# Zero-padded matmul operands cut to their real rows: 64 and 3 in place of 128

## The chip, the cores and the metric

One Trainium2 chip (trn2), one core. The metric is the device time of one execution in microseconds (us), median of several runs.

## The reference, cut to what matters

Two transformer-like layers on x (2 x 512 tokens, 256 channels), each a cross attention (16 heads) over a context and a feed-forward part with experts. The change touches three products of the feed-forward parts:

```python
# layer 0: one of 8 experts for each token (H = 512, C = 256)
h = einsum('nc,ech->neh', x, W1) + b1        # the chosen expert's row
h = gelu(h)
o = einsum('nh,ehc->nec', h, W2) + b2        # + b2: the bias of the chosen expert
o = o * scores
...
# layer 1: a shared expert for all tokens and 2 of 7 routed experts for each (I = 704, H = 256)
def _expert(h, g, u, d):
    return einsum('...i,hi->...h', silu(h @ g.T) * (h @ u.T), d)
out = _expert(x, sg, su, sd)
for e in range(7):
    out = out + w[..., e:e + 1] * _expert(x, rg[e], ru[e], rd[e])
```

The inner width 704 is 5 x 128 + 64.

## The kernel before, in words

The five engines run their own programs and meet at semaphores: PE (TensorE) in `*_pe`, VectorE in `*_dve`, ScalarE in `*_act`, GpSimd in `*_pool`, and SyncE, which only issues DMAs, in `*_sp`. Each engine takes its instructions in the order in which they are written. A matmul in float32 is carried out as two matmul instructions, each with its own weight load; one in bfloat16 as one.

**Order of the work.** Start, attention of layer 0 (`pe_step(0, s)`), the first expert stage (`ffn0_pe`, about 152 to 230 us), attention of layer 1 (`pe_step(1, s)`, to about 355 us), the shared expert (`shared_pe`, to 422 us), and the routed experts (`tiles1`, to the end).

**Attention** works by strips of 32 partitions: the scores (`pe_scores`, L716) and the weights (`pe_weights`, L727) contract over 32 rows that start at partition 32 * (i % 4), the outputs (`pe_outputs`, L744) use 128 rows and 32 output columns, and between them stand transposes (L734, L752, L290) and projections (L301, L321) of the full 128 x 128. The profile writes this form as rows*columns: 32*128, 128*32, 128*128. In `pe_first(0)` two of the scores alternate with one `queries_second` (L301): i = 0, 1, then L301, i = 2, 3, L301, and so on.

**First expert stage** (`ffn0_pe`): 16 tiles of 128 tokens. For each: two transposes (L1461), 16 instructions of the up matmul (L1473), then for the tile before it `down`: four float32 matmuls over 128 rows (eight L1484) and one bfloat16 matmul (L1486) that adds the bias. That one multiplies a 128 x 128 matrix of ones (`onesb`) with `BS`, which holds the bias of each expert in rows 0 to 2 (its three bfloat16 parts) and zeros in rows 3 to 127. The zeros come from a memset on GpSimd (L511), the rows by a DMA (L523). `beside(i)` puts transposes and projections of other stages between two tiles.

**Shared expert** (`shared_pe`): 12 chunks, 6 for each half of the tokens. Chunk n makes the up product (L1596) and then the down product of chunk n - 1 (`shared_down`, L1607, four matmuls of 256 columns). Chunks 5 and 11 hold the last 64 inner rows; `HS` and the weights are used with all 128 rows there, and the weights' rows 64 to 127 are zeros that the host appended (L2482 to L2485).

**Routed experts** (`tiles1`): 19 tiles of 128 rows in this input, numbered r. PE's order for each: gate product (`pe_up1`, eight L1672), transposes of the tile before (six L1685), transposes of the next tile's rows (two L2316), up product (eight L1672), down product of the tile before (`pe_down1`, twelve L1697: 6 chunks of 128 inner rows, the sixth with 64 real rows). ScalarE applies the SiLU (L1705), VectorE multiplies (L1724), both copy the transposed h to `HT`; rows 64 to 127 of its sixth chunk are set to zero once (L2381). ScalarE scales the output (L2345) and GpSimd adds it to the result by an indirect DMA (L2401), the first of which waits until the two stores of X to `out` (L2348, L2354) have landed.

**Weights of layer 1** (`load1`): for each of the eight experts (0 is the shared one) one DMA for gate and up and one for down (768 rows of 1 KB), both counted on the semaphore `w_e`, on which PE waits for 32 (L1613, L2326). SyncE issues experts 0 to 3 after the first expert stage and 4 and 5 after the attention; ScalarE issues 6 and 7 at the start of the routed stage, ahead of its first SiLU.

Of the kernel before, what the change touches and what calls it, by code (L numbers as in the profile page):

```python
# [57 lines left out]
def build(nc, A, out):  # L58
# [70 lines left out]
    bsp = W[0:8, a0 + 14592:a0 + 14976].bitcast(BF16).rearrange("p (s n) -> p s n", s=3)  # L129
    BSZ = W[:, 16384:17408]  # L130
    BS = W[:, 16384:17408].bitcast(BF16)
    b1r = W[0:32, 15360:15488]
# [183 lines left out]
    def half(bank, j):  # L316
        return PS[:, bank, (j % 2) * 256:(j % 2 + 1) * 256]
# [110 lines left out]
    def load1(q, e):  # L428

        gu, d = (A["sguT"], A["sdT"]) if e == 0 else (A["rguT"][e - 1], A["rdT"][e - 1])  # L430
        o = e * SLOT
        up = W[:, o:o + 4 * F1].rearrange("p (k n) -> p k n", k=2)
        dn = W[:, o + 4 * F1:o + SLOT].rearrange("p (k n) -> p k n", n=D)
        q.dma_start(up, gu.rearrange("(k p) n -> p k n", p=128)).then_inc(sem(f"w_{e}"), 16)
        q.dma_start(dn, d.rearrange("(k p) n -> p k n", p=128)).then_inc(sem(f"w_{e}"), 16)

# [57 lines left out]
    def pool_start():  # L494
# [15 lines left out]
        pool.memset(iota_j[:, 0:1], -1.0).then_inc(c, 1)  # L510
        pool.memset(BSZ, 0.0).then_inc(sem("bs_zero"), 1)  # L511
        pool.wait_ge(sem("small"), 16)
# [8 lines left out]
        pool.wait_ge(sem("bd"), 16)  # L521
        pool.wait_ge(sem("bs_zero"), 1)
        pool.dma_start(BS[0:3, :], bd.rearrange("s e n -> s (e n)")).then_inc(sem("bs"), 16)  # L523
        pool.memset(RB[1], 0.0).then_inc(sem("pads"), 1)
# [929 lines left out]
    def ffn0_pe(tiles, beside, mid=lambda i: None):  # L1454
# [22 lines left out]
        def down(i):  # L1477
# [7 lines left out]
            o = (i % E0) * D  # L1485
            pe.matmul(PS[:, bk, 0:D], onesb[:, :], BS[:, o:o + D], start=False, stop=True).then_inc(sem("down"), 1)  # L1486

# [112 lines left out]
    def shared_down(n):  # L1600
        b, j = n // NJ1, n % NJ1
        o = 4 * F1 + j * D
        pe.wait_ge(sem("mul"), n + 1)
        if b and j == 0:
            pe.wait_ge(sem("added"), 2)
        for t in range(4):
            m = pe.matmul(half(4 + t // 2, t), HS[:, n % 2, t * 128:(t + 1) * 128], W[:, o:o + D],  # L1607
                          start=(j == 0 and t % 2 == 0), stop=(j == NJ1 - 1), skip_group_check=True)
        m.then_inc(sem("down1"), 1)

    def shared_pe(beside):

        pe.wait_ge(*at(1, "w_0", 32))  # L1613
        for n in range(CHUNKS):
            shared_up(n)
            if n:
                shared_down(n - 1)
            beside(n)
# [71 lines left out]
    def pe_down1(r, slot):  # L1690
# [4 lines left out]
        for j in range(NJ1):  # L1695
            o = 4 * F1 + j * D
            m = pe.matmul(PS[:, 6, 0:D], HT[:, r % 2, j, :], W[:, bass.ds(slot * SLOT + o, D)],  # L1697
                          start=(j == 0), stop=(j == NJ1 - 1))
# [610 lines left out]
    def tiles1(n):  # L2309
        def pe_way():  # L2310
# [11 lines left out]
            for r in range(n):  # L2322
                slot = pe.value_load(tei[0:1, r:r + 1], min_val=0, max_val=E1 - 1) + 1
                pe.wait_ge(sem("xs1_ready"), r + 1)
                if r < E1:
                    pe.wait_ge(*at(1, f"w_{r + 1}", 32))  # L2326
                pe_up1(r, 0, slot)
# [34 lines left out]
        def dve_way():  # L2362
# [17 lines left out]
            take_slots(0)  # L2380
            dve.memset(HT[64:128, :, 5, :], 0.0).then_inc(*v.up())  # L2381
            for h in range(2):
# [76 lines left out]
def laid_out(i, np):  # L2459
# [21 lines left out]
    a["sguT"] = np.concatenate([sg[:, :whole], su[:, :whole], sg[:, whole:], su[:, whole:]], 1)  # L2481
    padding = NJ1 * 128 - F1  # L2482
    a["sdT"] = c(np.pad(i["L1_ffn_sd"].T, ((0, padding), (0, 0))))
    a["rguT"] = np.concatenate([i["L1_ffn_rg"].transpose(0, 2, 1), i["L1_ffn_ru"].transpose(0, 2, 1)], 2)
    a["rdT"] = c(np.pad(i["L1_ffn_rd"].transpose(0, 2, 1), ((0, 0), (0, padding), (0, 0))))  # L2485
    a["cols"] = column_constants(i, np)
# [16 lines left out]
```

## Time and profile before

| | |
|---|---|
| time, median of 3 runs | 589.46 us (586.01 to 592.86) |
| the profiled execution's own time | 586.01 us |
| its span, first to last instruction | 584.8 us |
| PE busy | 535.2 us, 92% (2865 matmul instructions) |
| VectorE, ScalarE, GpSimd busy | 259.2, 208.3, 85.5 us |
| mean granted clock of TensorE | 0.957 |
| moved by DMAs | 54.70 MB |

PE is the matmul side of TensorE, PEld its weight loads, DVE is VectorE, ACT ScalarE, POOL GpSimd, SPq the DMA issues of SyncE. A matmul's busy time overlaps its successor's, so the pace is read from starts, not from durations. In "2" of the page the span is cut into 40 equal slices; PEclk is the clock that TensorE was granted, in tenths.

### The profile page before, as it was taken

The numbers are of one execution on the slowest core, as the hardware profiler recorded it, in microseconds if no ns is written. First come the engines' busy times: TensorE is split into PE (matmuls) and PEld (weight loads), VectorE is DVE, ScalarE is ACT, GpSimd is POOL, SyncE is SP. The second block draws the span as 40 slices with busy tenths as digits, with TensorE's granted clock in tenths as the row PEclk, the third lists the DMA queues.
The fourth block names the chain that finished last, engine by engine and source line by source line (L and its number), as shares of the span: only waits on it lengthen the run. The fifth ranks groups of instructions, "written<-read, shape, count | busy, mean of one in ns | idle before, by whom it ended". The sixth has DMA issues, their size and how long they took to land.

```text
span 584.8 us, 8024 instructions
## 1 busy us (share of the span) xinstructions
PE 535.2 (92%) x2865; PEld 360.8 (62%) x2867; DVE 259.2 (44%) x767; ACT 208.3 (36%) x393; POOL 85.5 (15%) x125
## 2 busy tenths in 40 slices
PE   1998999889989998898699989999999999999995
PEld 1455455554878997665344434665677777777773
DVE  4476777563247273673555633243322222222120
ACT  2445444443347653154434472231121222122221
POOL 2300600022102200100000000007302122211222
PEclk9999999998999999669788897999999999999999
DMA  8400006993113220690000006102582222122212
GB/s 299 156 1 0 1 2 225 367 361 124 35 36 108 87 69 27 237 389 23 2 1 0 2 0 250 56 1 91 159 319 37 30 35 37 27 38 28 37 18 25
DMA packets 39167, 54.70 MB, mean 94 GB/s; under 512 B 3213, under 2 KB 32845, under 8 KB 39120
## 3 DMA queue, kind: packets, MB, share of 16 engines
q1 hardware_dynamic: 29840, 40.46, 20.5%
q0 software_dynamic: 4336, 6.75, 6.0%
q10 hardware_dynamic: 4944, 6.89, 3.5%
q8 instruction: 26, 0.43, 0.3%
q14 instruction: 21, 0.17, 0.1%
HBM read 39.58 MB, written 14.51 MB: 92 GB/s over the span
## 4 chain that ended last, share of the span: by engine, by line
PE 80%; DVE 6%; ACT 5%; DMA 3%; POOL 3%; issue 2%; SPq 0%; POOLq 0%; DVEq 0%; ACTq 0%
PE PS L1672 15%; PE PS L716 9%; PE PS L727 9%; PE PS L1697 8%; PE PS L744 6%; PE PS L1473 4%; PE PS L1484 4%; PE PS L301 4%; PE PS L321 4%; PE PS L1596 4%; POOL scratch_rows L1436 2%; PE PS L1685 2%; PE PS L1607 2%; PE PS L734 2%; PE PS L290 2%
## 5 line engine op out<-in xcount | busy, mean ns | idle before, releaser
L880 DVE TENSOR_REDUCE W<-PS 128x2 f32<-128x512 f32 x128 | 84.9, 687 | 65.6 <-PE PS L716 64.8
L716 PE MATMUL PS<-W 32*128 32x256 f32 x512 | 97.9, 433 | 7.5 <-ACT W L578 6.0
L727 PE MATMUL PS<-W 32*128 32x512 f32 x256 | 94.6, 669 | 2.0 <-ACT W L972 1.3
L1672 PE MATMUL PS<-W,PR 128*128 x304 | 96.0, 459 | 0.0
L716 PEld LDWEIGHTS PS<-W 32*128 32x128 f32 x512 | 64.3, 202 | 40.1 <-issue 19.1
L1672 PEld LDWEIGHTS PS<-W,PR 128*128 128x128 f32 x304 | 56.3, 190 | 25.3
L1697 PE MATMUL PS<-W,PR 128*128 x228 | 52.4, 379 | 0.7 <-DVE PR L1718 0.7
L2401 POOL DMA_INDIRECT out<-PR,slots x19 | 29.5, 1555 | 137.3 <-ACT PR L2345 110.2
L1697 PEld LDWEIGHTS PS<-W,PR 128*128 128x128 f32 x228 | 43.2, 190 | 9.7 <-issue 1.0
L972 ACT ACTIVATE PR<-PS 128x512 f32<-128x512 f32 x64 | 35.0, 599 | 20.9 <-PE PS L727 20.7
L972 ACT ACTIVATE W<-PS 128x512 f32<-128x512 f32 x64 | 34.9, 598 | 19.8 <-PE PS L727 19.8
L1596 PE MATMUL PS<-XT,W 128*128 128x512 f32 x88 | 41.3, 611 | 0.0
L727 PEld LDWEIGHTS PS<-W 32*128 32x128 f32 x256 | 30.5, 192 | 15.2 <-ACT W L972 6.4
L1717 DVE COPY PR<-PS 128x128 f32<-128x128 f32 x19 | 5.5, 292 | 76.8 <-PE PS L1685 76.8
L2345 ACT ACTIVATE PR<-PS,slots 128x256 f32<-128x256 f32 x19 | 9.0, 473 | 85.6 <-PE PS L1697 82.4
L1724 DVE TENSOR_TENSOR VR<-VR,PS 128x704 f32<-128x704 f32 x19 | 16.9, 887 | 34.0 <-PE PS L1672 34.0
L976 ACT ACTIVATE W<-PS 128x512 f32<-128x512 f32 x16 | 9.6, 597 | 62.1 <-PE PS L744 62.1
L1473 PE MATMUL PS<-PR,W 128*128 128x128 f32 x256 | 31.2, 275 | 0.0
L1484 PE MATMUL PS<-W,PR 128*128 128x256 f32 x128 | 30.4, 381 | 0.0
L1473 PEld LDWEIGHTS PS<-PR,W 128*128 128x128 f32 x256 | 29.9, 192 | 0.1
L1705 ACT ACTIVATE VR<-PS 128x704 f32<-128x704 f32 x19 | 14.4, 757 | 41.6 <-PE PS L1672 41.6
L1596 PEld LDWEIGHTS PS<-XT,W 128*128 128x128 f32 x88 | 16.8, 196 | 18.0 <-issue 17.7
(264 smaller groups left out, 685.1 us busy)
## 6 DMA issues: line engine op xcount, KB each, us to landing
W<-in_L_ffn_W SPq DMA_DIRECT2D x16, 512.0 KB, 9.9
W<-in_rguT SPq DMA_DIRECT2D x5, 1408.0 KB, 10.9
W<-in_rdT SPq DMA_DIRECT2D x5, 768.0 KB, 12.5
W<-in_mask SPq DMA_DIRECT2D x3, 1024.0 KB, 13.9
scratch_rows<-W SPq DMA_DIRECT2D x1, 2860.0 KB, 14.8
W<-in_rguT ACTq DMA_DIRECT2D x2, 1408.0 KB, 11.6
VR<-scratch_rows SPq DMA_DIRECT2D x19, 130.0 KB, 2.1
scratch_x<-W SPq DMA_DIRECT2D x1, 2048.0 KB, 14.2
```

The source lines that it names most:

```text
L301: m = pe.matmul(PS[:, bank, :], WH[:, wi, k, 128 * g:128 * (g + 1)], src[:, k, :], start=(k == 0), stop=(k == 1))
L716: m = pe.matmul(PS[:, u % 3, q * FK:(q + 1) * FK], QT[r:r + 32, g, c:c + 128], KT[r:r + 32, g, b * FK:(b + 1) * FK], start=True, stop=True)
L727: pe.matmul(PS[:, 3 + u % 3, :], KT[r:r + 32, g, b * FK + kb * 128:b * FK + (kb + 1) * 128], QT[r:r + 32, g, 512 * b:512 * (b + 1)], start ...
L744: m = pe.matmul(PS[32 * j:32 * j + 32, 6, :], VV[:, 2 * b + kb, h * VW:h * VW + 32], PX[s % 2][:, 4 * kb + j, :], start=(kb == 0), stop=(k ...
L880: dve.tensor_reduce(NM[:, s % 2, q:q + 2, c], PS[:, u % 3, :].rearrange("p (q n) -> p q n", q=2), AX, ALU.max).then_inc(sem("m_free"), 1)
L972: act.activation(PX[s % 2][:, i, :], PS[:, 3 + u % 3, :], ACT.Exp).then_inc(sem("e_free"), 1)
L1473: m = pe.matmul(PS[:, i % 2, j * 128:(j + 1) * 128], W[:, o:o + 128], XS0[:, i % 2, k, :], start=(k == 0), stop=(k == 1))
L1484: pe.matmul(PS[:, bk, 0:D], HT0[:, i % 2, j, :], W[:, o:o + D], start=(j == 0), stop=False)
L1596: m = pe.matmul(PS[:, 2 * (n % 2) + w, :], W[:, k * 2 * F1 + o:k * 2 * F1 + o + 128], XT[:, k, 512 * b:512 * b + 512], start=(k == 0), sto ...
L1672: m = pe.matmul(PS[:, b0 + hf, 0:352], XS[:, r % 2, k, :], W[:, bass.ds(slot * SLOT + o, 352)], start=(k == 0), stop=(k == 1))
L1697: m = pe.matmul(PS[:, 6, 0:D], HT[:, r % 2, j, :], W[:, bass.ds(slot * SLOT + o, D)], start=(j == 0), stop=(j == NJ1 - 1))
L2401: ins = pool.indirect_dma_start(out, off, YO[:, r % 2, :], None, compute_op=ALU.add)
```

## The change

It cuts three operands to the rows that hold data, and drops what filled the rest.

- The bias matmul of the first expert stage contracts over 3 rows (`onesb[0:3]`, `BS` of 3 partitions); the memset of `BS` and the semaphore that ordered it are gone.
- The last down chunk of the shared and of the routed experts contracts over 64 rows; the memset of `HT` is gone, and the host no longer appends zero rows.
- The down weights come by two DMAs for each expert, one of 5 x 128 rows and one of 64 rows, so PE waits for 48 on `w_e`.

```diff
--- before.py
+++ after.py
@@ -127,8 +127,7 @@
     mt = [W[:, 6400:6656], W[:, 6656:6912]]
     bsf = W[0:8, a0 + 14336:a0 + 14592]
     bsp = W[0:8, a0 + 14592:a0 + 14976].bitcast(BF16).rearrange("p (s n) -> p s n", s=3)
-    BSZ = W[:, 16384:17408]
-    BS = W[:, 16384:17408].bitcast(BF16)
+    BS = W[0:3, 16384:17408].bitcast(BF16)
     b1r = W[0:32, 15360:15488]
 
     ident = sb("ident", [128, 128], F32)
@@ -432,7 +431,8 @@
         up = W[:, o:o + 4 * F1].rearrange("p (k n) -> p k n", k=2)
         dn = W[:, o + 4 * F1:o + SLOT].rearrange("p (k n) -> p k n", n=D)
         q.dma_start(up, gu.rearrange("(k p) n -> p k n", p=128)).then_inc(sem(f"w_{e}"), 16)
-        q.dma_start(dn, d.rearrange("(k p) n -> p k n", p=128)).then_inc(sem(f"w_{e}"), 16)
+        q.dma_start(dn[:, 0:5, :], d[0:640, :].rearrange("(k p) n -> p k n", p=128)).then_inc(sem(f"w_{e}"), 16)
+        q.dma_start(dn[0:64, 5, :], d[640:704, :]).then_inc(sem(f"w_{e}"), 16)
 
 
 
@@ -508,7 +508,6 @@
         pool.memset(NM[:, :, :, :], 0.0).then_inc(c, 1)
         pool.wait_ge(c, CONSTS - 1)
         pool.memset(iota_j[:, 0:1], -1.0).then_inc(c, 1)
-        pool.memset(BSZ, 0.0).then_inc(sem("bs_zero"), 1)
         pool.wait_ge(sem("small"), 16)
         pool.tensor_copy(bsp[:, 0, :], bsf).then_inc(sem("bias_parts"), 1)
         for s in range(2):
@@ -519,8 +518,7 @@
         pool.wait_ge(sem("bias_parts"), 5)
         pool.dma_start(bd.rearrange("s e n -> e s n"), bsp).then_inc(sem("bd"), 16)
         pool.wait_ge(sem("bd"), 16)
-        pool.wait_ge(sem("bs_zero"), 1)
-        pool.dma_start(BS[0:3, :], bd.rearrange("s e n -> s (e n)")).then_inc(sem("bs"), 16)
+        pool.dma_start(BS, bd.rearrange("s e n -> s (e n)")).then_inc(sem("bs"), 16)
         pool.memset(RB[1], 0.0).then_inc(sem("pads"), 1)
         pool.wait_ge(sem("pads"), 1)
         pool.iota(RB[1][:, 0, R_TOKEN:R_TOKEN + 1].bitcast(I32), pattern=[[0, 1]], base=NB * S, channel_multiplier=1
@@ -1483,7 +1481,7 @@
                 o = expert(i) + 2 * F0 + j * D
                 pe.matmul(PS[:, bk, 0:D], HT0[:, i % 2, j, :], W[:, o:o + D], start=(j == 0), stop=False)
             o = (i % E0) * D
-            pe.matmul(PS[:, bk, 0:D], onesb[:, :], BS[:, o:o + D], start=False, stop=True).then_inc(sem("down"), 1)
+            pe.matmul(PS[:, bk, 0:D], onesb[0:3, :], BS[:, o:o + D], start=False, stop=True).then_inc(sem("down"), 1)
 
         first, last = tiles[0], tiles[-1]
         turn_x(first)
@@ -1599,18 +1597,18 @@
 
     def shared_down(n):
         b, j = n // NJ1, n % NJ1
-        o = 4 * F1 + j * D
+        r, o = ROWS1[j], 4 * F1 + j * D
         pe.wait_ge(sem("mul"), n + 1)
         if b and j == 0:
             pe.wait_ge(sem("added"), 2)
         for t in range(4):
-            m = pe.matmul(half(4 + t // 2, t), HS[:, n % 2, t * 128:(t + 1) * 128], W[:, o:o + D],
+            m = pe.matmul(half(4 + t // 2, t), HS[0:r, n % 2, t * 128:(t + 1) * 128], W[0:r, o:o + D],
                           start=(j == 0 and t % 2 == 0), stop=(j == NJ1 - 1), skip_group_check=True)
         m.then_inc(sem("down1"), 1)
 
     def shared_pe(beside):
 
-        pe.wait_ge(*at(1, "w_0", 32))
+        pe.wait_ge(*at(1, "w_0", 48))
         for n in range(CHUNKS):
             shared_up(n)
             if n:
@@ -1693,8 +1691,8 @@
         if r:
             pe.wait_ge(sem("y1_out"), r)
         for j in range(NJ1):
-            o = 4 * F1 + j * D
-            m = pe.matmul(PS[:, 6, 0:D], HT[:, r % 2, j, :], W[:, bass.ds(slot * SLOT + o, D)],
+            n, o = ROWS1[j], 4 * F1 + j * D
+            m = pe.matmul(PS[:, 6, 0:D], HT[0:n, r % 2, j, :], W[0:n, bass.ds(slot * SLOT + o, D)],
                           start=(j == 0), stop=(j == NJ1 - 1))
         m.then_inc(sem("down1"), 1)
 
@@ -2323,7 +2321,7 @@
                 slot = pe.value_load(tei[0:1, r:r + 1], min_val=0, max_val=E1 - 1) + 1
                 pe.wait_ge(sem("xs1_ready"), r + 1)
                 if r < E1:
-                    pe.wait_ge(*at(1, f"w_{r + 1}", 32))
+                    pe.wait_ge(*at(1, f"w_{r + 1}", 48))
                 pe_up1(r, 0, slot)
                 if r:
                     pe_turn_h1(r - 1)
@@ -2378,7 +2376,6 @@
 
             take_x(0)
             take_slots(0)
-            dve.memset(HT[64:128, :, 5, :], 0.0).then_inc(*v.up())
             for h in range(2):
                 shared_add(1, h)
             for r in range(n):
@@ -2479,10 +2476,9 @@
     sg, su = i["L1_ffn_sg"].T, i["L1_ffn_su"].T
     whole = F1 // 128 * 128
     a["sguT"] = np.concatenate([sg[:, :whole], su[:, :whole], sg[:, whole:], su[:, whole:]], 1)
-    padding = NJ1 * 128 - F1
-    a["sdT"] = c(np.pad(i["L1_ffn_sd"].T, ((0, padding), (0, 0))))
+    a["sdT"] = c(i["L1_ffn_sd"].T)
     a["rguT"] = np.concatenate([i["L1_ffn_rg"].transpose(0, 2, 1), i["L1_ffn_ru"].transpose(0, 2, 1)], 2)
-    a["rdT"] = c(np.pad(i["L1_ffn_rd"].transpose(0, 2, 1), ((0, 0), (0, padding), (0, 0))))
+    a["rdT"] = c(i["L1_ffn_rd"].transpose(0, 2, 1))
     a["cols"] = column_constants(i, np)
     return a
```

## Rows read from the trace of the kernel before

**Rows 1.** Page: granted clock by slice; shares of the chain that ended last.

```profile
PEclk9999999998999999669788897999999999999999
...
PE 80%; DVE 6%; ACT 5%; DMA 3%; POOL 3%; issue 2%; SPq 0%; POOLq 0%; DVEq 0%; ACTq 0%
```

**Rows 2.** Windows of two stages: us, busy time by engine, PEclk, DMA share, GB/s.

```profile
185.00:232.00 47.00, 44.92 (x307) 40.91 (x305) 23.32 (x89) 24.88 (x69) 3.86 (x4) 1.00 0.22 67
421.00:500.00 79.00, 79.00 (x345) 58.76 (x344) 22.37 (x73) 15.75 (x27) 12.49 (x8) 1.00 0.36 95
```

**Rows 3.** Timeline of POOL, 0 to 22 us: start, us, instruction, idle before it.

```profile
14.41 0.39 POOL L513 CAST W<-W 8x256 bf16<-8x256 f32 x1 [10.04 <-DMA W<-in_L_ffn_b]
```

**Rows 4.** Timeline of all engines, 419 to 432 us.

```profile
421.36 3.01 ACTq L435 DMA_DIRECT2D W<-in_rdT  x1
...
421.99 1.28 DVE L1648 TENSOR_TENSOR X<-X,PS 128x512 f32<-128x512 f32 x2 [0.48 <-PE PS L1607]
...
424.37 4.90 PE L1672 MATMUL PS<-W,PR 128*128 x16
424.41 0.76 ACT L1705 ACTIVATE VR<-PS 128x704 f32<-128x704 f32 x1 [5.33 <-PE PS L1672]
```

**Rows 5.** Timeline of PE, 137 to 153 us.

```profile
137.69 0.66 PE L752 MATMUL PS<-ident,W 128*128 128x128 f32 x4
138.19 1.89 PE L321 MATMUL PS<-WP,CT 128*128 128x256 f32 x8
140.01 1.13 PE L727 MATMUL PS<-W 32*128 32x512 f32 x4
141.07 1.99 PE L321 MATMUL PS<-WP,CT 128*128 128x256 f32 x8
142.99 1.13 PE L727 MATMUL PS<-W 32*128 32x512 f32 x4
...
149.06 0.60 PE L752 MATMUL PS<-ident,W 128*128 128x128 f32 x4
149.50 1.89 PE L321 MATMUL PS<-WP,CT 128*128 128x256 f32 x8
151.23 1.04 PE L290 MATMUL PS<-ident,W 128*128 128x128 f32 x8
```

**Rows 6.** Timeline of PE, 385 to 422 us.

```profile
398.68 1.97 PE L1607 MATMUL PS<-W,PR 128*128 128x256 f32 x8 [0.97 <-DVE X L1648]
...
410.80 3.60 PE L1596 MATMUL PS<-XT,W 128*128 128x512 f32 x8
414.23 1.89 PE L1607 MATMUL PS<-W,PR 128*128 128x256 f32 x8
...
419.78 0.44 PE L2316 MATMUL PS<-ident,VR 128*128 128x128 f32 x2 [0.22 <-DMA VR<-scratch_rows]
```

**Rows 7.** Groups by line and shape: busy us, mean ns, idle before.

```profile
L1685 PE MATMUL PS<-ident,VR 128*64 128x128 f32 x19 | 5.2, 273 | 0.0
```

**Rows 8.** Timeline of PE, 502 to 509 and 568 to 584 us.

```profile
502.90 0.82 PE L1685 MATMUL PS<-ident,VR 128*128 128x128 f32 x6
...
503.77 2.53 PE L1672 MATMUL PS<-W,PR 128*128 x8
...
574.11 0.82 PE L1685 MATMUL PS<-ident,VR 128*128 128x128 f32 x6
```

**Rows 9.** Timeline of PE, 160 to 165 and 177 to 185 us.

```profile
164.57 0.41 PE L1461 MATMUL PS<-ident,PR 128*128 128x128 f32 x2 [1.86 <-DVE PR L1526]
...
183.58 0.44 PE L1461 MATMUL PS<-ident,PR 128*128 128x128 f32 x2 [0.50 <-DMA PR<-scratch_x]
```

**Rows 10.** Timeline of PE, 34 to 48 us.

```profile
36.51 1.98 PE L301 MATMUL PS<-XT,W 128*128 128x512 f32 x4
...
39.49 1.98 PE L301 MATMUL PS<-XT,W 128*128 128x512 f32 x4
...
42.48 1.98 PE L301 MATMUL PS<-XT,W 128*128 128x512 f32 x4
```

## The prediction

> **What bounds the kernel now.** I read the page first: TensorE (PE) carries 80% of the chain that ended last, all else together a fifth [rows 1]. Then I read the time by stretches: in the first expert stage (185 to 232 us) PE is busy 44.9 of 47 us, in the routed stage (421 to 500 us) 79.0 of 79 us, both at a granted clock of 1.00 [rows 2]. There, what lengthens PE lengthens the kernel, and what another engine saves is lost. Last I looked in the timeline for PE's own waits: those near the changed matmuls are 1.86 and 0.50 us early in the first expert stage and 0.97 and 0.22 us in the shared expert [rows 6, 9]; only they can hide anything.
>
> **What leaves the other engines.** POOL's memset of BSZ stands before 10.04 us in which POOL waits for the biases' DMA [rows 3]: worth nothing, and without that wait it would only bring forward a load that PE first needs after 150 us. DVE's memset of HT stands before an add (L1648) for which DVE idles 0.48 us, waiting for PE's L1607 [rows 4]: nothing. The down weights shrink from 768 to 704 KB in eight loads, and each becomes two DMAs. SP issues six of the eight far ahead of their use and has nothing queued behind them but each other: nothing, if their landing stays hidden behind the attention. ACT issues the other two, and its first SiLU (L1705) stands behind the issues, at 424.41, right after the last of them, which took 3.01 us. The SiLU's result, at 425.17, is needed by the third group of eight L1672, halfway through the sixteen that start at 424.37 and take 4.9 us, so near 426.8: 1.6 us are free. Two more issues cost from 0 (the queue has less to move, and its transfers may be what holds the issue) to 6.0 us (two as long as that one), of which 4.4 us would show [rows 4]. I take 0: that long issue comes behind three others in a full queue, and the added transfer is a twelfth of its size.
>
> **What the shorter matmuls cost.** Their count stays: the sixth down chunk contracts over 64 rows in place of 128, the bias matmul over 3. The question is what a change of form does, since each short one stands between full ones. The timeline of PE around 140 us answers it for 32 rows, if each time is read from the start of a group to the start of the next [rows 5]:
> - Eight L321 with 128*128 neighbours on both sides: 149.50 to 151.23, 1.73 us.
> - Eight L321 entered from 128*128, left to 32*128: 138.19 to 140.01, 1.82 us. Leaving for another form costs 0.09 us.
> - Eight L321 entered from 32*128 and left to it: 141.07 to 142.99, 1.92 us. A group that has changed form loses another 0.10 us, on its own second step.
> - The short form pays as well: four L727 (two matmuls side by side on different strips, two steps each) take 140.01 to 141.07, 1.06 us, where two steps of 0.43 us would do; 0.43 is an eighth of the 3.43 us of eight L1596 of the same width, 410.80 to 414.23 [rows 6]. Again 0.20 us. The full and the short step are equal, so fewer rows save nothing.
> - Transposes pay less on their second step: four L752 take 0.50 us after a change (137.69 to 138.19) and 0.44 us without (149.06 to 149.50): 0.06 us.
>
> So an excursion into a short form of several instructions costs 0.20 us inside it and 0.19 us in its neighbours, 0.39 us. One of a single instruction costs 0.09 + 0.09 and the next group's second step: 0.24 us if transposes follow, 0.28 us if full matmuls do.
>
> The page TensorEngine Tiling (Array Packing) of the Trainium skill says, under Key Properties, that a change of the tiling mode, not of the tile alone, drains the engine. By that rule the change goes the wrong way, and its price here would be that of the rows above.
>
> None of the rows has a matmul of 64 or 3 rows. From above, a change costs the 0.20 us of the 32-row rows. From below it costs 0: the sixth L1685 of each tile is a 128*64 (19 of them), and the six L1685 and two L2316 around one run in 0.87 us (502.90 to 503.77), 0.109 us each, as if nothing had changed [rows 7, 8]. Below 0 nothing points: equal steps exclude a gain. I take the 32-row price for both, since rows that narrow the contraction are nearer than a transpose that narrows the output. Both ends stay in the range.
>
> The same page says, under Restrictions, that column tiling excludes transposes of FP32; by that the 128*64 rows would be no change of mode, and no evidence for a free one.
>
> **The sum.**
> - Routed experts, 19 tiles, each ending in two L1697 of 64 rows: seventeen are followed by full L1672, 17 x 0.39 = 6.6 us; the last but one by transposes (574.11) [rows 8], 0.35; the last by nothing, 0.19. Together 7.2 us, all on the path.
> - First expert stage, 16 bias matmuls (L1486). The first lies before 1.86 us of PE idle (164.57): hidden. The chain leaves PE at the end of the fourth (for ACT, SP and a DMA) and comes back at 183.58 after 0.50 us of idle: the fourth's exit and all of the fifth are hidden. The last has no group of this stage behind it. Left are 14 entries at 0.09 and 12 exits, ten to transposes (0.09 + 0.06) and two to full matmuls (0.19): 1.3 + 1.5 + 0.4 = 3.2 us [rows 5, 9].
> - Shared expert, two excursions of eight instructions: the first stands before 0.97 us in which PE waits for DVE (398.68) and is swallowed; without that cover 0.4 us more. The second comes right after PE's last wait (419.78) and costs 0.39 us [rows 6].
>
> 7.2 + 3.2 + 0.4 = 10.8 us. The profiled execution took 586.0 us (span 584.8), so the sum gives 596.8 us. It is the fastest of three runs whose median is 589.5; the same 10.8 us on the median is 600.3 us. What is late next is PE itself.
>
> **Rivals.**
> - A, free forms, not slower: PE changes form at no price where the short matmul starts at partition 0, inside the rows that its neighbours use, as at the 128*64 transposes. For it: those 19. Against: the L716 after each L301 start at partition 64, then 0, then 64 in program order, and the rounds take 2.98 and 2.99 us (36.51, 39.49, 42.48) [rows 10]: the place makes no difference. The point that decides is the step between the two short L1697: 0.22 us means A. Price 0: 589.5 us.
> - B, half a form is free, 3 rows are not: only the first expert stage pays, 3.2 us, 592.7 us. For it the 128*64 again; against, that those are transposes.
> - C, a new wait or a lower clock on top: ACT's two issues as long as the longest, 600.3 + 4.4 = 604.7 us; or the pauses let the clock fall, which stands at 6 tenths in two slices of the attention that follows the first expert stage, and at 9 in both expert stages [rows 1]; 5% lost over 160 us of routed work is 8 us, 608.3 us. Against: PE would still be busy but for some 0.4 us in each tile.
>
> **How the numbers follow.** Forecast 0.72, A 0.11, B 0.10, C 0.07. The time is the forecast's, 600.3 us; its own range is 595 to 605, as the runs of before differ by 6.9 us. B and A pull the low end to 592, C the high end to 606. About 1% (5.9 us) is what a measurement of this kernel can tell from no change. Slower by more: 19 of 20 forecast cases, all of C, a quarter of B, 0.78. Within 1%: the rest of these and nearly all of A, 0.20. Faster: 0.02.
>
> **What would show it.** Right: L1697 splits into two forms, 190 of 128*128 and 38 of 64*128; each routed tile is 0.39 us longer, with 0.32 us between its two short L1697 in place of 0.22; L1486 is a form of 32 or 3 rows, and its tile is 0.24 us longer; PE stays busy in the routed stage. Wrong: routed tiles of the same length (A, B), a PE wait on ACT near 427 us, or PEclk below 9 after 421 us (C). If only the leaving loss or only the second-step loss came, the sum would be about half, 5 us.

## The result, and the profile after

The changed kernel takes 596.70 us (median of 4 runs, 595.65 to 597.82), the kernel before 587.75 us beside it (4 runs). The ratio is 1.0151 (95%: 1.0104 to 1.0198), so 8.9 us slower, between 6.1 and 11.6 us. The forecast was 600.3 us (range 592 to 606) on a base of 589.5 us, a growth of 10.8 us.

First the page, as it was read before: granted clock by slice, and the shares of the chain that ended last.

```profile
PEclk9997999996999999659879898999999999999998
...
PE 85%; DVE 7%; ACT 4%; DMA 2%; issue 2%; POOL 0%; SPq 0%; DVEq 0%; POOLq 0%; ACTq 0%
```

PE still makes the chain. Two slices ahead of the first expert stage, the fourth and the tenth, stand at 7 and 6 tenths of the clock, where those of before stood at 9 and 8 [rows 1]; this comes back below. Then the same two stages by windows, moved by the 7 and 10 us by which this execution reaches them later: us, busy time and count of PE, PEld, DVE, ACT, POOL, PEclk, DMA share, GB/s.

```profile
192.00:239.00 47.00, 47.00 (x308) 40.48 (x308) 24.22 (x93) 24.46 (x67) 3.86 (x4) 1.00 0.21 65
431.00:510.00 79.00, 79.00 (x331) 54.73 (x330) 20.66 (x66) 15.75 (x27) 12.49 (x8) 1.00 0.37 93
```

PE is at least as full as before (the first window of before takes in the pause at the end of its stage, this one doesn't) and its clock is as high, yet in the routed stage it gets through 331 matmul instructions in 79 us where it got through 345 [rows 2]. PE waits for nobody; each round of its work has become longer. Groups by line and shape (busy us, mean ns of one, idle before) name the new shape of the routed stage; L1484 (3*128, 16 of them) and L1605 (64*128, 16) are the other two:

```profile
L1695 PE MATMUL PS<-W,PR 128*128 x190 | 44.2, 380 | 0.7 <-DVE PR L1716 0.7
L1695 PE MATMUL PS<-W,PR 64*128 x38 | 13.2, 428 | 0.0
```

The price shows where starts are read. Here is PE's timeline (start, us, instruction) through one routed tile of the changed kernel, from the last two down matmuls of the tile before. L1695 is the down product (L1697 before), L1670 gate and up (L1672), L1683 and L2314 the transposes (L1685, L2316).

```profile
444.67 0.70 PE L1695 MATMUL PS<-W,PR 64*128 x2
445.30 2.63 PE L1670 MATMUL PS<-W,PR 128*128 x8
447.77 0.82 PE L1683 MATMUL PS<-ident,VR 128*128 128x128 f32 x6
...
448.64 2.53 PE L1670 MATMUL PS<-W,PR 128*128 x8
451.01 2.95 PE L1695 MATMUL PS<-W,PR 128*128 x12
453.89 2.63 PE L1670 MATMUL PS<-W,PR 128*128 x8
456.36 0.82 PE L1683 MATMUL PS<-ident,VR 128*128 128x128 f32 x6
```

The same stretch of the kernel before, with the start of its tile ahead:

```profile
437.31 0.82 PE L1685 MATMUL PS<-ident,VR 128*128 128x128 f32 x6
...
440.55 2.75 PE L1697 MATMUL PS<-W,PR 128*128 x12
443.14 2.53 PE L1672 MATMUL PS<-W,PR 128*128 x8
445.50 0.82 PE L1685 MATMUL PS<-ident,VR 128*128 128x128 f32 x6
```

The twelve down matmuls take 451.01 to 453.89, 2.88 us, where they took 2.59; the eight gate matmuls after them take 2.47 us, where they took 2.36. The eight L1670 ahead of the down product (448.64 to 451.01) take 2.37 us, as if nothing had changed. The two short ones take 444.67 to 445.30, 0.63 us, where two steps of 0.216 would be 0.43. The tile (447.77 to 456.36) is 8.59 us long, 0.39 more than the 8.20 of before (437.305 to 445.504).

The bias matmul in the first expert stage, after and then before:

```profile
211.17 1.89 PE L1482 MATMUL PS<-W,PR 128*128 128x256 f32 x8
213.00 0.28 PE L1484 MATMUL PS<-W,onesb 3*128 3x256 bf16 x1
213.21 0.65 PE L305 MATMUL PS<-ident,W 128*128 128x128 f32 x4
213.70 0.38 PE L1459 MATMUL PS<-ident,PR 128*128 128x128 f32 x2
```

```profile
202.32 1.89 PE L1484 MATMUL PS<-W,PR 128*128 128x256 f32 x8
204.05 0.27 PE L1486 MATMUL PS<-W,onesb 128*128 128x256 bf16 x1
204.16 0.60 PE L306 MATMUL PS<-ident,W 128*128 128x128 f32 x4
204.60 0.38 PE L1461 MATMUL PS<-ident,PR 128*128 128x128 f32 x2
```

Start to start: 1.83 for 1.73, 0.21 for 0.11, 0.49 for 0.44. That is 0.10 + 0.10 + 0.05 us, 0.25 in all, for a matmul that itself needs no more time than it did.

**By stages.** The starts of the first and the ends of the last instructions give each stage of the two profiled executions. Their spans, 584.8 and 601.6 us, are 16.8 us apart, more than the medians: the one is among the shortest of its kernel, the other lies about 6 us above its kernel's (a time is some 1.2 us longer than its span). So the stages must say which part of it is the change's:

| stage, us | before | after | growth | forecast |
|---|---|---|---|---|
| start to first bias matmul | 162.44 | 169.88 | 7.44 | 0 |
| first bias matmul to the end of the last | 67.49 | 70.59 | 3.10 | 3.2 |
| from there to the shared expert's first matmul | 124.73 | 125.36 | 0.63 | 0 |
| shared expert, to the first gate matmul | 67.13 | 65.92 | -1.21 | 0.4 |
| first gate matmul to last down matmul | 156.71 | 164.02 | 7.31 | 7.2 |

The growths of the first expert stage and of the routed stage are the forecast's. The routed stage repeats within 0.4 us in all profiled kernels with full rows (156.71 to 157.09 us); the first expert stage varies more, 67.49 to 68.33 us in the six with the full bias matmul, so its 3.10 us are good to some 0.8 us. In two other stages the clock is mixed in. The 7.44 us lie where the change touches none of PE's work, with the two low slices named above; from 130 to 160 us the granted clock is 0.77 where it was 0.94. Two experiments below bear on whether the change does that. The shared expert begins with eight matmuls of 512 columns that lasted 4.89 us before (from 354.66 us) and 3.70 us after (from 365.83 us), since the granted clock was still 0.74 there before and was 1.00 after; its growth can be read only around the changed matmuls.

These are in PE's timeline (L1605 is its down product, L1607 before):

```profile
408.65 1.97 PE L1605 MATMUL PS<-W,PR 128*128 128x256 f32 x8 [0.56 <-DVE X L1646]
...
429.39 0.44 PE L2314 MATMUL PS<-ident,VR 128*128 128x128 f32 x2
429.83 1.99 PE L1605 MATMUL PS<-W,PR 64*128 64x256 f32 x8
431.75 2.63 PE L1670 MATMUL PS<-W,PR 128*128 x8
434.23 0.38 PE L2314 MATMUL PS<-ident,VR 128*128 128x128 f32 x2
434.44 4.90 PE L1670 MATMUL PS<-W,PR 128*128 x16
```

The wait for DVE is 0.56 us where it was 0.97 [rows 6]: it swallowed 0.41 us, the first excursion. From the two transposes to the first gate matmul it is 2.36 us, before 419.78 to 421.79, 2.01 us; the 2.48 us of the eight gate matmuls were 2.36. So the second excursion took 0.35 + 0.12 = 0.47 us in place of 0.39. The excess lies between the two transposes and the first short matmul: 0.44 us (429.39 to 429.83) where it was 0.27 (419.78 to 420.06), 0.17 more where 0.09 was taken. It is not a price of this change of form, though. The same kernel in another execution (the change again, below) has 0.09 more there, 0.36 us:

```profile
423.45 0.44 PE L2314 MATMUL PS<-ident,VR 128*128 128x128 f32 x2
423.81 1.99 PE L1605 MATMUL PS<-W,PR 64*128 64x256 f32 x8
```

With 2.29 us from the transposes to the gate matmul (425.74) and 2.47 for the eight gate matmuls, it pays 0.28 + 0.11 = 0.39 us, the forecast's price. What held the 429.83 matmul for the rest, 0.08 us, no row names; at the same place full rows took 0.27 us in one kernel and 0.31 us in another (e3_rest).

ACT's timeline over its DMA issues answers the forecast's worst rival:

```profile
428.92 0.52 ACTq L433 DMA_DIRECT2D W<-in_rguT  x1
...
432.85 2.16 ACTq L435 DMA_DIRECT2D W<-in_rdT  x1
435.06 0.76 ACT L1703 ACTIVATE VR<-PS 128x704 f32<-128x704 f32 x1 [6.00 <-PE PS L1670]
```

From the first to the last there are six issues where there were four, and the longest, the last, is 2.16 us where it was 3.01 [rows 4]. The SiLU starts 0.62 us after the start of the sixteen L1670 (434.44); it started 0.04 us after theirs before. PE didn't notice (its sixteen from 434.44 take 4.90 us as before), as 1.6 us were free.

### The profile page after: what moved, and what is told of

Read it like the earlier page. It is cut to its first block, busy times and chain, and to the rows that moved or that the text cites. A ratio compares the mean times of both kernels' runs of the same rounds, so it can differ in the third digit from the quotient of the medians.

```text
span 601.6 us, 8029 instructions
## 1 busy us (share of the span) xinstructions
PE 554.9 (92%) x2865; PEld 362.5 (60%) x2867; DVE 259.3 (43%) x766; ACT 208.8 (35%) x393; POOL 84.6 (14%) x124
## 4 chain that ended last, share of the span: by engine, by line
PE 85%; DVE 7%; ACT 4%; DMA 2%; issue 2%; POOL 0%; SPq 0%; DVEq 0%; POOLq 0%; ACTq 0%
PE PS L1670 16%; PE PS L714 10%; PE PS L725 9%; PE PS L1695 8%; PE PS L742 6%; PE PS L1594 5%; PE PS L1471 4%; PE PS L1482 4%; PE PS L300 4%; PE PS L320 4%; PE PS L1605 3%; PE PS L1683 2%; PE PS L289 2%; PE PS L732 2%; DVE W L878 2%
## 5 line engine op out<-in xcount | busy, mean ns | idle before, releaser
L714 PE MATMUL PS<-W 32*128 32x256 f32 x512 | 100.1, 442 | 7.2 <-ACT W L576 5.3
L725 PE MATMUL PS<-W 32*128 32x512 f32 x256 | 98.3, 706 | 1.7 <-ACT W L970 1.3
L1670 PE MATMUL PS<-W,PR 128*128 x304 | 97.9, 466 | 0.0
L714 PEld LDWEIGHTS PS<-W 32*128 32x128 f32 x512 | 65.7, 207 | 41.0 <-issue 20.4
L1670 PEld LDWEIGHTS PS<-W,PR 128*128 128x128 f32 x304 | 54.9, 190 | 30.2 <-issue 6.0
L1695 PE MATMUL PS<-W,PR 128*128 x228 | 56.1, 388 | 0.7 <-DVE PR L1716 0.7
L1695 PEld LDWEIGHTS PS<-W,PR 128*128 128x128 f32 x228 | 41.7, 189 | 15.0 <-issue 7.3
L725 PEld LDWEIGHTS PS<-W 32*128 32x128 f32 x256 | 32.1, 201 | 14.2 <-ACT W L970 6.3
```

The costliest lines, as they stand in the source:

```text
L714: m = pe.matmul(PS[:, u % 3, q * FK:(q + 1) * FK], QT[r:r + 32, g, c:c + 128], KT[r:r + 32, g, b * FK:(b + 1) * FK], start=True, stop=True)
L725: pe.matmul(PS[:, 3 + u % 3, :], KT[r:r + 32, g, b * FK + kb * 128:b * FK + (kb + 1) * 128], QT[r:r + 32, g, 512 * b:512 * (b + 1)], start ...
L1670: m = pe.matmul(PS[:, b0 + hf, 0:352], XS[:, r % 2, k, :], W[:, bass.ds(slot * SLOT + o, 352)], start=(k == 0), stop=(k == 1))
L1695: m = pe.matmul(PS[:, 6, 0:D], HT[0:n, r % 2, j, :], W[0:n, bass.ds(slot * SLOT + o, D)], start=(j == 0), stop=(j == NJ1 - 1))
```

## The experiments

Ten kernels ran. Where a ratio is given, it is to the kernel before, run beside it.

**Each part alone.** The first kernel is the one before with the bias matmul cut to 3 rows, the second the one before with the sixth down chunks cut to 64 rows, the third the changed kernel with the matmuls left at 128 rows: the DMAs and the host's arrays are all that is left of the change in it. It keeps the zero rows of the shared expert's weights and the two memsets, so no kernel drops the memsets alone.

```diff
# e1_bias3
-            pe.matmul(PS[:, bk, 0:D], onesb[:, :], BS[:, o:o + D], start=False, stop=True).then_inc(sem("down"), 1)
+            pe.matmul(PS[:, bk, 0:D], onesb[0:3, :], BS[0:3, o:o + D], start=False, stop=True).then_inc(sem("down"), 1)
# e2_chunk64
...
+        r, o = ROWS1[j], 4 * F1 + j * D
...
-            m = pe.matmul(half(4 + t // 2, t), HS[:, n % 2, t * 128:(t + 1) * 128], W[:, o:o + D],
+            m = pe.matmul(half(4 + t // 2, t), HS[0:r, n % 2, t * 128:(t + 1) * 128], W[0:r, o:o + D],
...
+            n, o = ROWS1[j], 4 * F1 + j * D
-            m = pe.matmul(PS[:, 6, 0:D], HT[:, r % 2, j, :], W[:, bass.ds(slot * SLOT + o, D)],
+            m = pe.matmul(PS[:, 6, 0:D], HT[0:n, r % 2, j, :], W[0:n, bass.ds(slot * SLOT + o, D)],
# e3_rest
...
+        rest = 64 if e else 128
...
-        q.dma_start(dn, d.rearrange("(k p) n -> p k n", p=128)).then_inc(sem(f"w_{e}"), 16)
+        q.dma_start(dn[:, 0:5, :], d[0:640, :].rearrange("(k p) n -> p k n", p=128)).then_inc(sem(f"w_{e}"), 16)
+        q.dma_start(dn[0:rest, 5, :], d[640:640 + rest, :]).then_inc(sem(f"w_{e}"), 16)
```

> The kernel before with only the bias matmul cut to 3 rows; everything else, the memset included, as before. If changes of form are the cause: each of the 16 tiles of the first expert stage pays 0.09 us on the way in, 0.09 on the way out and 0.06 (transposes) or 0.10 (full matmuls) on the next group's second step, 3.1 us in that stage (first to last bias matmul 67.5 -> 70.6 us), nothing in the routed stage: 0.5% slower. If the other edits (DMAs, memsets) carried the loss: no change here at all.

> The kernel before with only the last down chunk of the shared and the routed experts contracted over 64 rows on TensorE; the padded weights, their single DMA and the memset stay. Changes of form: 7.2 us in the routed stage (first gate matmul to last down matmul 156.7 -> 164.0 us) and 0.4 us ahead of it, 1.3% slower. If the two DMAs for each expert or the freed rows carried the loss: 156.7 us as before.

> The changed kernel with every matmul at its full rows again: the down weights of the routed experts come without padding by two DMAs, while the shared expert's keep their padding rows and BS and HT keep their memsets. Changes of form: the stage lengths of before, 67.5 and 156.7 us within 0.3 us, ratio 1.000 +- 0.005. If the DMAs had a part: the routed stage longer than 156.7 us, or a wait of TensorE for ScalarE in its first tile.

| kernel | time, us | ratio (95%) | first expert stage | routed stage |
|---|---|---|---|---|
| before | 588.91 | | 67.49 | 156.71 |
| e1_bias3 | 589.81 | 1.0021 (0.9983 to 1.0059) | 72.03 | 156.74 |
| e2_chunk64 | 594.44 | 1.0122 (1.0066 to 1.0178) | 68.33 | 164.01 |
| e3_rest | 588.33 | 0.9973 (0.9927 to 1.0019) | 67.85 | 156.71 |

The two stages are those of the table above, from the profiled executions. The cut to 64 rows makes the whole of the routed stage's growth, 164.01 - 156.71 = 7.30 us, and nearly all of the time's. The DMAs and the arrays cost nothing that can be measured; they may save up to 0.7%. The cut to 3 rows shows the same steps as in the changed kernel: from one L1486 at 197.78 to the transposes at 197.99 it is 0.21 us, and 0.49 us on to the next group. Its first expert stage grew by 4.5 us, not by 3.1. The other 1.4 us come with a lower clock at the stage's start, which stands at half from 165.4 to 168.8 us, a loss of 1.7 us: eight down matmuls (L1484) last 2.70 us where others last 1.89, and the window that holds them (columns as above) has a clock of 0.77.

```profile
167.21 2.70 PE L1484 MATMUL PS<-W,PR 128*128 128x256 f32 x8
```

```profile
167.00:171.00 4.00, 4.00 (x20) 3.17 (x20) 0.00 (x0) 1.79 (x6) 0.00 (x0) 0.77 0.00 0
```

This dip stands within the first seven microseconds after the first bias matmul in three of the five profiled executions with a bias matmul of 3 rows (this one, e8_two_trips and the change again) and in none of the seven without. The wait for DVE ahead of it is no longer than in the kernel before, 1.76 us against 1.86 [rows 9]. Whether the change brings the dip or these executions happened to have it, no run settles; it never stood in the routed stage.

The ratio of this kernel is a miss by size, though: 3.2 us would be 1.0054, near the edge of the interval. What the first expert stage gains in length in the profile, the times show only in part.

**Where a change of form begins.** Here both cuts are made to 96 rows, to see whether any contraction shorter than 128 rows pays or only one that fits a half of them.

```diff
-            pe.matmul(PS[:, bk, 0:D], onesb[:, :], BS[:, o:o + D], start=False, stop=True).then_inc(sem("down"), 1)
+            pe.matmul(PS[:, bk, 0:D], onesb[0:96, :], BS[0:96, o:o + D], start=False, stop=True).then_inc(sem("down"), 1)
...
+    TAKEN1 = [128, 128, 128, 128, 128, 96]
...
-            o = 4 * F1 + j * D
-            m = pe.matmul(PS[:, 6, 0:D], HT[:, r % 2, j, :], W[:, bass.ds(slot * SLOT + o, D)],
+            n, o = TAKEN1[j], 4 * F1 + j * D
+            m = pe.matmul(PS[:, 6, 0:D], HT[0:n, r % 2, j, :], W[0:n, bass.ds(slot * SLOT + o, D)],
```

> The kernel before with the bias matmul and the last down chunks cut to 96 rows (of them real: 3 and 64, the rest zeros as before). If the cost lies in leaving the full form, and 96 rows still need the whole array: steps of 0.216 us throughout, stages of 67.5 and 156.7 us, ratio 1.000 +- 0.005. If any operand shorter than 128 rows costs: as the whole change, 10.8 us, 1.8% slower, with steps of 0.31 us around these matmuls.

588.98 us, ratio 1.0011 (0.9972 to 1.0050). By shape, and one tile of PE's timeline:

```profile
L1698 PE MATMUL PS<-W,PR 96*128 x38 | 11.3, 379 | 0.0
```

```profile
451.99 2.76 PE L1698 MATMUL PS<-W,PR 128*128 x12
454.59 2.53 PE L1673 MATMUL PS<-W,PR 128*128 x8
456.95 0.82 PE L1686 MATMUL PS<-ident,VR 128*128 128x128 f32 x6
```

The twelve take 2.60 us and the eight after them 2.36, the lengths of the kernel before; the routed stage is 156.88 us and the first expert stage 67.50. So 96 rows are as good as 128, and 64 are not. The same run bears on the 7.44 us ahead of the first bias matmul: here that matmul stands at 167.06 us, late as in the changed kernel (169.88), with no measurable change of the time. The late start is a matter of the clock in one execution.

**Half the columns.** The forecast had one form that seemed free, the transposes of 64 columns [rows 7, 8]. In this kernel a real matmul gets that form: the bias is added for the first 64 tokens of each tile alone, through 64 columns of weights, between two pairs of full matmuls (the bias of tokens 64 to 127 is left out).

```diff
...
+                if j == NJ0 - 1:
+                    c = (i % E0) * D
+                    pe.matmul(PS[0:64, bk, 0:D], onesb[:, 0:64], BS[:, c:c + D], start=False, stop=False, skip_group_check=True)
...
```

> The kernel before with its bias matmul over all 128 rows, but with 64 output columns of weights instead of 128 (tokens 64 to 127 of each tile go without the bias), placed ahead of the last down matmul of the tile. If narrowing the output to half changes the form as narrowing the rows does: 0.31 us to its start, 0.21 us from it to the next matmul and 0.32 us for the step after. If half a width of columns is free, as for the 128*64 transposes: 0.216, 0.109 and 0.216 us, and a first expert stage of 67.5 us.

```profile
199.61 1.46 PE L1487 MATMUL PS<-W,PR 128*128 128x256 f32 x6
201.00 0.30 PE L1486 MATMUL PS<-W,onesb 128*64 128x256 bf16 x1
201.23 0.70 PE L1487 MATMUL PS<-W,PR 128*128 128x256 f32 x2
201.76 0.60 PE L306 MATMUL PS<-ident,W 128*128 128x128 f32 x4
```

Six steps take 1.39 us where 6 x 0.216 = 1.30 would do (0.09 to leave); the short matmul's own step is 0.23 us, not the 0.11 of its full form (0.12); and the two after it take 0.53 us for 0.43 (0.10). A half-width matmul pays at both ends, like a half-height one, and the first expert stage is 71.40 us long. What is free is the transpose of that form, and the evidence for rivals A and B was an exception. The two differ in type as well, bfloat16 here and float32 in the transposes; no run separates that. Its one execution took 590.85 us beside 587.51.

**Whose is the second step?** The bias matmul of 3 rows is issued twice (so the bias is added twice). The distance of the two says what the step right after a change costs where the weight load is short.

```diff
-            pe.matmul(PS[:, bk, 0:D], onesb[:, :], BS[:, o:o + D], start=False, stop=True).then_inc(sem("down"), 1)
+            pe.matmul(PS[:, bk, 0:D], onesb[0:3, :], BS[0:3, o:o + D], start=False, stop=False)
+            pe.matmul(PS[:, bk, 0:D], onesb[0:3, :], BS[0:3, o:o + D], start=False, stop=True).then_inc(sem("down"), 1)
```

> The kernel before with the bias matmul of 3 rows issued twice in a row (the bias is added twice). It tells what the second step after a change is. If a fixed cost of the change (0.06 to 0.10 us whatever is loaded): the two start 0.17 to 0.21 us apart. If the step is lengthened by the weight load, which is not fetched ahead there (190 ns at float32 matmuls gives +0.10, 141 ns at transposes +0.06), then a load of 90 ns gives about 0.12 us, hardly more than the 0.109 us without a change.

```profile
201.98 0.28 PE L1486 MATMUL PS<-W,onesb 3*128 3x256 bf16 x1
202.10 0.27 PE L1487 MATMUL PS<-W,onesb 3*128 3x256 bf16 x1
202.30 0.66 PE L306 MATMUL PS<-ident,W 128*128 128x128 f32 x4
```

They are 0.12 us apart, 0.01 more than a full bias matmul and what follows it (204.05 to 204.16 above), where the second of two short float32 matmuls loses 0.10. So the second step is not dear by its form; what differs is the weight load. Three lengths of load, and what each added to the second step after a change: 190 ns (full float32 matmuls) 104 ns, 141 ns (transposes) 56 ns, 93 to 95 ns (the second bias matmul) 10 to 11 ns. Each is the load's length less some 85 ns, as if one load after each change were not fetched ahead of its matmul. Its one execution took 596.38 us beside 587.51.

The same loss stands where no form changes. In e3_rest, all at full rows, the first down matmul behind two transposes starts 0.03 us late (0.31 us for 0.27) at the end of the shared expert:

```profile
416.39 0.44 PE L2318 MATMUL PS<-ident,VR 128*128 128x128 f32 x2
416.70 1.99 PE L1609 MATMUL PS<-W,PR 128*128 128x256 f32 x8
```

Its eight take 1.83 us to the next start (418.53) for the usual 1.73, and the 0.10 us more lie on the second step (320 ns for 216). So the second step's loss belongs to an interrupted run of loads, which a change of form brings and a short hold-up can bring as well. That reading fits all of these; no run changed the load alone.

**Twice the changes.** From the changed kernel, the sixth chunk is cut into two halves of 128 columns and one of them moved between the third and the fourth chunk, so that each tile has two excursions. The second kernel does the same to the kernel before, at full rows.

```diff
-        for j in range(NJ1):
...
+        for j, c in ((0, None), (1, None), (2, None), (5, 0), (3, None), (4, None), (5, 128)):
+            n, o, w = ROWS1[j], 4 * F1 + j * D + (c or 0), D if c is None else 128
...
```

> The changed kernel with the short chunk of each routed tile split into two halves of 128 output columns, one behind the third chunk and one at the end of the tile, so that each tile has four changes of form in place of two; each matmul is twice as many instructions of half the length. Cost by change of form: another 0.39 us for each of 19 tiles, 7.4 us, routed stage 164.0 -> 171.4 us, less or more by what the split alone costs (its control). If the cost lay in the 64 rows themselves and not in the changes: 164.0 us as in the changed kernel.

> The control of the last: the kernel before, with the sixth chunk over all 128 rows, split into the same two halves of columns in the same two places. No change of form, so the routed stage should stay at 156.7 us, within 0.2 us (four steps of 0.11 us in place of two of 0.216). The split doubles the weight loads of that chunk: should they bind, up to 0.08 us a step more, 0.3 us a tile, 6 us in all.

The down product and what follows it in PE's timeline, with two excursions, and then at full rows:

```profile
453.52 3.35 PE L1695 MATMUL PS<-W,PR 128*128 x14
456.80 2.63 PE L1670 MATMUL PS<-W,PR 128*128 x8
```

```profile
440.76 2.77 PE L1697 MATMUL PS<-W,PR 128*128 x14
443.37 2.53 PE L1672 MATMUL PS<-W,PR 128*128 x8
```

3.28 us against 2.61 for the same fourteen matmuls. The routed stages are 171.64 and 157.09 us: 14.55 us for two excursions a tile where one cost 7.31. The price goes by the number of changes. It doesn't go by the number of short matmuls, of which there are twice as many here: in the shared expert eight of them make one excursion at the price of two (only the first of their eight starts is followed by a long step, 0.32 us, the next six by 0.216). The split by itself adds 0.38 us to the stage, more than the 0.2 us that were allowed for, and nothing that the time shows (ratio 0.9992, 0.9947 to 1.0037) where with short rows it costs 2.5% (603.51 us beside 587.51, ratio 1.0252, 1.0174 to 1.0331).

**The change again, and a use of the rule.** The first kernel is the changed one unaltered, to see which of its stages come out again. The second takes the kernel before and merges two groups of full projections (L321) in the attention that stood apart between strips of 32 rows, which saves two changes of form.

```diff
-            elif s == 7 and i in (3, 5):
+            elif s == 7 and i == 3:
...
-                for j in (i - 3, i - 2):
+                for j in range(4):
...
```

> The changed kernel once more, on another chip and in more runs, since the stages that hold its matmuls grew by 10.8 us in its trace and its median by 8.95 us only (ratio 1.015, 1.010 to 1.020). If the price is the 10.8 us of the stages: ratio 1.018 +- 0.005, and again 164.0 us from the first gate matmul to the last down matmul. If part of it is given back elsewhere in the kernel: 1.012 or less.

> The kernel before with two changes of form fewer: in the last step of layer 0's attention the two groups of eight L321 stand together instead of with four L727 between them. By the price of a change the stretch from the first L321 of these to the end of the attention's last L727 gets shorter by 0.39 us (4.84 -> 4.45 us from the first of those L321 at 138.19 to the pause after the L727 at 142.99), ratio 0.999, below what the clock's times can tell. If the order of these groups is paid by a wait elsewhere (the L727 that follow feed ScalarE later): no gain up to the first bias matmul.

The change again: 595.54 us, ratio 1.0156 (1.0096 to 1.0215), which is 9.2 us by the ratio and 7.0 us between the medians; routed stage 164.01 us. The ratio lies inside the range for the stages' 10.8 us (1.013 to 1.023) and above the 1.012 of time given back, so it decides little between them. The first bias matmul stands at 161.51 us, earlier than before the change. So the late start of the first profile was not the change's. The first expert stage is 72.02 us, with the low clock of e1_bias3 at its start.

The merged projections gave nothing: 589.12 us, ratio 1.0037 (0.9994 to 1.0079). PE's timeline, to be read against rows 5:

```profile
138.40 3.62 PE L321 MATMUL PS<-WP,CT 128*128 128x256 f32 x16
141.95 1.13 PE L727 MATMUL PS<-W 32*128 32x512 f32 x6
143.76 1.12 PE L727 MATMUL PS<-W 32*128 32x512 f32 x2 [0.67 <-ACT W L972]
145.66 3.44 PE L744 MATMUL PS<-W,VR 128*32 128x512 f32 x16 [0.78 <-ACT W L972]
```

The last of these in the kernel before:

```profile
145.38 1.92 PE L744 MATMUL PS<-W,VR 128*32 128x512 f32 x16 [1.26 <-ACT W L972]
```

The sixteen take 3.55 us, where two groups with a change took 1.82 and 1.92 us, 0.19 more. From the first L321 to the L744 it is 7.26 us, though, and 7.19 before (138.19 to 145.38): PE waits for ACT's L972 here, 1.26 us in one wait before and 0.67 + 0.78 now, so the saving went into the wait. (The stretch of 4.84 us that was expected to shrink doesn't stand in the trace: 138.19 to 142.99 is 4.80 us, and the pause begins only at the end of the L727, at 144.12.) L744 then lasted 3.44 us for 1.92, at a granted clock of 0.55 (145.6 to 149 us) where it was 1.00; whether that came from the waits or would have come anyway, one profile doesn't say. No kernel of these beats the one before.

## Why the prediction was right, and where it was off

- **PE sets the pace of both expert stages, so each added step shows.** Held: 47.00 of 47 and 79.00 of 79 us busy, and both stages grew by what was summed.
- **Price of an excursion.** Leaving was forecast at 0.09 us, the second step at 0.10 for full matmuls and 0.06 for transposes. The single steps: into the 64 rows 309 ns for 216, between the two short ones 320, out 306, and the second gate matmul 400 ns for 296. That is 0.09, 0.10, 0.09 and 0.10, the price that the 32-row strips show [rows 5]. The profile of before held the answer once it was read from start to start. The page TensorEngine Tiling (Array Packing) of the Trainium skill says under Key Properties that a change of tiling mode drains TensorE; the trace agrees in that each change costs, 0.09 us.
- **Sums.** First expert stage 3.10 us (3.2 forecast), routed stage 7.31 us, of which the 0.12 belong to the shared expert's last excursion (7.2), shared expert 0.35 + 0.12 (0.39, which the change again shows). In all 3.10 + 0.35 + 7.31 = 10.8 us, as summed. That it fits to a tenth is partly luck: the small misses cancel, the first expert stage varies by 0.8 us by itself, and in three other executions with 3 rows, those with the dip of the clock, it grew by 4.5 to 4.9 us.
- **Covers.** DVE's wait swallowed the first shared excursion, as said. The second one takes its 0.28 us inside the shared expert, and yet the stage grew by some 0.1 us: where the clock is full throughout, it is 65.83 to 66.03 us with full rows (e1_bias3, e3_rest, e4_rows96, e5_col64, e6_bias3_twice) and 65.92 to 66.06 with 64 (after, e8_two_trips, the change again). PE waits for the rows of the first routed tile there with the change and without it, and a part of the excursion was covered, which the forecast did not have. The extra DMA issues cost nothing, at the end of the range that was taken: ACT's issues last 6.09 us where they lasted 5.43, well inside 1.6 us of slack. e3_rest shows the same by itself: a routed stage of 156.71 us.
- **The bounds' reason was wrong.** The lower bound of the change's price was set by the 128*64 transposes as a free half form. e5_col64 shows that a matmul of half width pays 0.09 at each end as well. The argument that they are no evidence was in the text; it was right, and A and B had more chance, 0.21, than they deserved.
- **The total.** By the ratios the time grew by 8.9 and 9.2 us in two measurements (8.95 and 7.0 us between medians), not by 10.8. Both intervals hold 10.8 us (6.1 to 11.6 us, 5.7 to 12.7 us). All executions on record, 29 of the changed kernel and 63 of the one before, have medians of 596.75 and 588.50 us, 8.2 apart, so the shortfall is more than the chance of four runs. The forecast's 600.3 us was 3.6 us over the time: 1.9 us by the growth, 1.7 us by its base, 589.46 us, where a fourth run brought the median to 587.75.
- **Where the shortfall lies.** The parts alone, by their ratios, give 1.2 us (3 rows), 7.2 us (64 rows, against the 7.7 us that the changed kernel shows in its last two stages) and -1.6 us (the rest, between -4.3 and 1.1); their intervals are too wide to place it. An estimate that takes the clock out, as if all time went with it, is sharper: the mean of span times mean granted clock is 559.3 us for the kernel before (59 executions), 568.6 for the changed one (29), 561.5 for 3 rows alone (12) and 566.8 for 64 rows alone (6). That is 9.3 us for the change, 2.2 for 3 rows and 7.5 for 64. So the granted clock doesn't account for the shortfall, of which some 1.5 us are left, 0.9 of them in the part of the 3 rows (3.1 by its steps).
- **Two places shorter than before.** Neither was in the forecast. From the last down matmul to the end it is 5.79 and 5.58 us in the two executions of the changed kernel, 6.27 in the kernel before (5.69 to 6.47 in the others with full rows there). And the first bias matmul stands at 161.0 and 161.5 us in e8_two_trips and the change again, at 162.2 to 162.4 us in five kernels that keep the memset of `BS` and have the same clock of 0.99 up to 155 us. Whether the dropped memset has to do with that, no run tried. The remainder stays open.
- **The clock's rival (C)** did not come where it was placed: in the routed stage PEclk stays at 1.00, and ACT's issues held nobody. A spell at half the clock, 1.7 us, came in the first expert stage instead, in three of five executions with 3 rows; that it follows from the change isn't shown. The low slices ahead of 155 us appear without the change too (e4_rows96) and not always with it (the change again).

## What to carry to other kernels

Zero rows in a matmul's operands cost PE nothing here (a float32 step of 256 columns is 0.216 us at 128, 96 and 64 rows alike); cutting a contraction from 128 to 64 or 3 rows between full ones adds about 0.4 us for each excursion (0.25 for a lone bfloat16 matmul), and 96 rows cost nothing. Cut the padding in the DMA if the traffic matters, keep it in the matmul, and put matmuls of one short form side by side. Count changes of form only where PE has no wait behind it: in the attention the saved changes came back as a longer wait for ACT.

## What the runs showed of the hardware

- The second step after a change of form is longer by 104, 56 and 10 to 11 ns where the weight load takes 190, 141 and 93 to 95 ns. Full rows after a hold-up of 0.03 us show the same 104 ns. That the load is not fetched ahead there fits, and wasn't tried by itself.
- The border lies between 64 and 96 rows: 0.09 us at each change at 64, less than 0.01 at 96.
- Half width pays in a bfloat16 matmul (0.09 us in, 0.12 us on its own step) and doesn't in a float32 transpose (0.109 us steps on both sides).
- Leaving two transposes for a 64-row matmul takes 0.09 us, as leaving matmuls does (203, 202 and 202 ns for 110 in e2_chunk64, e8_two_trips and the change again); one execution of four has 0.17 us there.
- In two executions of the changed kernel the first bias matmul stands at 161.5 and 169.9 us, by the granted clock of the attention (0.94 and 0.77 from 130 to 160 us). Three of the other kernels (e4_rows96, e5_col64, e6_bias3_twice) have it late as well, at 166.6 to 167.4 us.
